# Second attentions computed by tiles of destinations, with x and the bias added in PSUM by TensorE

**Profile.** The page is one execution under the profiler, slowest core; times in us unless marked ns, Lnnn a source line. Parts: engine busy times, 40 slices in busy tenths (PEclk is TensorE's granted clock), DMA queues, the critical chain, the costliest instruction groups (busy, mean ns, idle before and its releaser), DMA issues.

```text
span 448.6 us, 6606 instructions
## 1 busy us (share of the span) xinstructions
PE 427.1 (95%) x2539; PEld 373.6 (83%) x2539; DVE 334.1 (74%) x700; ACT 248.6 (55%) x372; POOL 11.2 (2%) x30
## 2 busy tenths in 40 slices
PE   8999999999999999999999998999979999989972
PEld 7888888889889889898899877878868888779962
DVE  6888798795885887977875565875598982654785
ACT  7864874745756647546585421244467753225930
POOL 1000000000000000000000001020000000010001
PEclk9999999999999999999999999999999999999985
DMA  8968758368276383482752052434447420000001
GB/s 293 349 237 255 251 192 296 110 212 249 68 248 209 105 270 118 159 259 80 256 210 72 26 159 73 133 106 140 164 156 241 143 72 0 1 1 1 0 2 70
DMA packets 25279, 67.15 MB, mean 150 GB/s; under 512 B 2144, under 2 KB 2208, under 8 KB 25248
## 3 DMA queue, kind: packets, MB, share of 16 engines
q1 hardware_dynamic: 25104, 66.71, 45.6%
q10 hardware_dynamic: 144, 0.02, 0.0%
HBM read 65.94 MB, written 0.79 MB: 149 GB/s over the span
## 4 chain that ended last, share of the span: by engine, by line
PE 83%; DVE 10%; ACT 3%; issue 2%; POOL 1%; POOLq 0%; DVEq 0%
PE heads_ps L1299 25%; PE acc_ps L1327 24%; PE heads_ps L1408 11%; PE acc_ps L1351 4%; PE acc_ps L1299 3%; PE misc_ps L1358 2%; PE misc_ps L1437 2%; PE misc_ps L1378 2%; DVE stats L926 1%; PE heads_ps L1444 1%; DVE w_lo L808 1%; PE acc_ps L1549 1%; PE heads_ps L1641 1%; DVE product L855 1%; DVE z L1027 1%
## 5 line engine op out<-in xcount | busy, mean ns | idle before, releaser
L808 DVE TENSOR_TENSOR w_lo<-w_raw,w_hi 128x2304 fp32r<-128x2304 f32 (+1 forms) x48 | 109.4, 2287 | 18.0 <-ACT w_hi L516 17.9
L516 ACT ACTIVATE w_hi<-w_raw 128x2304 fp32r<-128x2304 f32 (+1 forms) x48 | 91.3, 1909 | 17.7 <-PE heads_ps L1299 13.6
L1299 PE MATMUL heads_ps<-w_hi,xt_hi 128*128 128x512 f32 x216 | 63.5, 357 | 0.0
L1299 PE MATMUL heads_ps<-w_hi,xt_lo 128*128 128x512 f32 x216 | 62.1, 351 | 0.0
L1299 PE MATMUL heads_ps<-w_lo,xt_hi 128*128 128x512 f32 x216 | 61.6, 348 | 0.0
L1327 PE MATMUL acc_ps<-w_hi,z_hi 128*128 128x512 f32 x216 | 47.5, 341 | 1.7 <-ACT z_hi L585 1.7
L899 DVE SCALAR_TENSOR_TENSOR z<-heads_ps,bias_one,z 128x256 f32<-128x256 f32 x64 | 27.7, 478 | 25.8 <-ACT z L577 25.8
L1327 PE MATMUL acc_ps<-w_lo,z_hi 128*128 128x512 f32 x216 | 46.5, 337 | 0.0
L1327 PE MATMUL acc_ps<-w_hi,z_lo 128*128 128x512 f32 x216 | 46.4, 337 | 0.0
L572 ACT ACTIVATE z<-heads_ps,bias_neg 128x256 f32<-128x256 f32 x64 | 26.6, 467 | 26.4 <-PE heads_ps L1408 26.4
L1327 PEld LDWEIGHTS acc_ps<-w_lo,z_hi 128*128 128x128 f32 x216 | 36.8, 188 | 4.9
(11 more groups left out here) (196 smaller groups left out, 696.7 us busy)
## 6 DMA issues: line engine op xcount, KB each, us to landing
w_raw<-in_L_gnn_W SPq DMA_DIRECT2D x32, 1152.0 KB, 5.7
w_raw<-in_L_gnn_W SPq DMA_DIRECT2D x16, 768.0 KB, 4.7
homes<-in_L_gnn_a_src SPq DMA_DIRECT2D x9, 384.0 KB, 5.2
homes<-in_L_gnn_a_dst SPq DMA_DIRECT2D x9, 384.0 KB, 6.8
w_raw<-in_L_gnn_W SPq DMA_DIRECT2D x6, 384.0 KB, 6.2
xb<-in_L_gnn_b SPq DMA_DIRECT2D x6, 384.0 KB, 4.9
homes<-in_L_gnn_att_src SPq DMA_DIRECT2D x4, 256.0 KB, 4.3
homes<-in_L_gnn_att_dst SPq DMA_DIRECT2D x4, 256.0 KB, 5.4
```

The costliest lines, as they stand in the source:

```text
L516: act.activation(w_hi[:, u % SLOTS, 0:size], w_raw[:, u % RAWS, 0:size], ACT.Copy).then_inc(split_hi, 1)
L808: dve.tensor_tensor(w_lo[:, j, 0:size], w_raw[:, u % RAWS, 0:size], w_hi[:, j, 0:size].bitcast(F32), ALU.subtract).then_inc(split_lo, 1)
L1299: ins = pe.matmul(to[:, q:q + size], x_part[:, k, tile_k], w_part[:, o + q:o + q + size], start=opens and not (shared and t == 1 and n == ...
```

**Old kernel.**

| what | before |
|---|---|
| median of 3 runs | 449.97 us (449.96 to 450.15) |
| profiled execution: time, span | 450.44 us, 448.6 us |
| granted TensorE clock, mean | 0.984 |
| busy: PE, DVE, ACT | 427.1, 334.1, 248.6 us |
| chain that ended last: PE, DVE, ACT, issue | 83%, 10%, 3%, 2% |
| layer 0's second attention, sum_done 1 to the normalised tile 1 | about 259.0 to 278.8 us |
| layer 2's | about 382.9 to 402.1 us |

**Computes.**

```python
# x: 256 nodes x 768. Each of four layers: x = layernorm(x + layer(x)).
# Layers 0 and 2 are two graph attentions in a row: heads 8 x 768 or 4 x 512, elu,
# and then ONE head of width 768, the "second attention":
h = z @ W2                                      # 256 x 768, summed over all heads of z
alpha_s, alpha_d = (h * a_src).sum(-1), (h * a_dst).sum(-1)
e = leaky_relu(alpha_s[src] + alpha_d[dst], 0.2)
e = exp(e - segment_max(e, dst)[dst])
alpha = e / (segment_sum(e, dst)[dst] + 1e-16)
out = segment_sum(h[src] * alpha[:, None], dst) + b
x = layernorm(x + out)
# layer 1: a normalised graph convolution (x @ W, 768 x 768); layer 3: 12 heads of 64
```

**Patch.** In both second attentions: VectorE computes the middle bank's share of tile 1's scores first, then tile 0's, and adds the third bank's share last; ScalarE copies a tile of h once its scores are done (before, tile 0 was copied first). TensorE spreads the source scores as soon as they are there, without the destination scores. Softmax, division, transposes and the split of the attention run by tile of destinations. TensorE starts the banks of the sums with identity times xb in fp32 and adds the messages to them; VectorE's pass that scaled and added is gone, statistics and normalisation read PSUM. Matmuls on zeros: 8, 13 and 10 become 2, 3 and 6. The load of layer 1's bias waits for the sums and not for the pass that is gone.

```diff
-        WARM_START, WARM_SCORES, WARM_SOFTMAX, WARM_NORM = 16, 8, 13, 10
+        WARM_START, WARM_SCORES, WARM_TURN, WARM_NORM = 16, 2, 3, 6
...
             def second_attention(a):                     # ScalarE
-                for t in range(T):
-                    if t:
-                        act.wait_ge(scores_ready, 2 * T * (a + 1))
-                    act.wait_ge(sum_done, T * (a // (H0 + 1)) + t + 1)
-                    act.activation(h_hi[:, h_home(a), t, :], acc_ps[:, t * D:(t + 1) * D], ACT.Copy)
-                exps(a)
-                copy_attention(a)
+                def high_sum(t):
+                    act.wait_ge(scores_ready, 2 * T * a + 2 * t + 2)
+                    act.activation(h_hi[:, h_home(a), t, :], acc_ps[:, t * D:(t + 1) * D], ACT.Copy)
+                high_sum(0)
+                for d in range(T):
+                    act.wait_ge(logit_masked, a * T + d + 1)
+                    act.activation(logit[:, d, :], logit[:, d, :], ACT.Prelu, bias=score_dst[:, d:d + 1],
+                                   alpha=NEG_SLOPE).then_inc(rectified, 1)
+                    act.wait_ge(tile_max_ready, n + d + 1)
+                    act.wait_ge(rectified, a * T + d + 1)
+                    act.activation(expd[:, d, :], logit[:, d, :], ACT.Exp, bias=neg_max[:, d:d + 1])
+                    if d == 0:
+                        high_sum(1)
+                for d in range(T):
+                    act.wait_ge(tile_attn_turned, n + d + 1)
+                    act.activation(at_hi[:, :, d * P:(d + 1) * P], second_turned(d), ACT.Copy)
...
+            def second_scores(a):                        # VectorE
+                dve.wait_ge(sum_done, T * n + 1)
+                for e in range(2):
+                    dve.tensor_tensor_reduce(product[:, e, shared], acc_ps[:, D:2 * BANK], vectors[:, e, shared],
+                                             1.0, 0.0, ALU.mult, ALU.add, part_score[:, e:e + 1])
+                for e, score in enumerate((score_src, score_dst)):
+                    dve.tensor_tensor_reduce(product[:, e, :], acc_ps[:, 0:D], vectors[:, e, :],
+                                             1.0, 0.0, ALU.mult, ALU.add, score[:, 0:1])
+                h_low(a, 0)
+                dve.wait_ge(sum_done, T * (n + 1))
+                for e, score in enumerate((score_src, score_dst)):
+                    dve.tensor_tensor_reduce(product[:, e, rest], acc_ps[:, 2 * BANK:3 * BANK], vectors[:, e, rest],
+                                             1.0, part_score[:, e:e + 1], ALU.mult, ALU.add, score[:, 1:2])
...
             def second_softmax(a, masks):
-                scores(a, D, 0); h_low(a, 0); scores(a, D, 1)
-                softmax_max(a, masks)
-                h_low(a, 1)
-                softmax_count(a, masks)
-                at_low(a)
+                for d in range(T):
+                    # masked logits and their maximum, neg_top, neg_max of tile d alone
+                tile_weights(0)      # times counts, denominator, reciprocal, division: one tile
+                h_low(a, 1)
+                tile_weights(1)
+                for d in range(T):
+                    dve.tensor_tensor(at_lo[:, :, cols], second_turned(d), at_hi[:, :, cols].bitcast(F32),
+                                      ALU.subtract)
...
-            def second_norm(l, a):
+            def second_norm(l):
                 for t in range(T):
                     for c in range(2):
-                        norm_piece(l, t, c, lambda t, q, ps: dve.scalar_tensor_tensor(
-                            y[:, t, q], ps, rdenom[:, t:t + 1], xb[:, t, q], ALU.mult, ALU.add))
+                        dve.wait_ge(out_done, 2 * (T * l + t) + c + 1)
+                        moments(t, c, whole(t))          # whole(t): tile t in heads_ps
+                        if (t, c) == (1, 0) and l == 0:
+                            scaled_norm(0)
                     variance(l, t)
-                for t in range(T):
-                    normalise(l, t)
+                if l:
+                    scaled_norm(0)
+                scaled_norm(1)
...
             def spread_scores(a):
-                pe.wait_ge(scores_ready, (a + 1) * 2 * T)
+                pe.wait_ge(scores_ready, (a + 1) * 2 * T - 1)
...
             def second_attention(l, a):                  # TensorE
-                keep_warm(heads_ps[:, 0:BANK], WARM_SCORES)
+                add_x(0, 1)                              # identity x xb, fp32, start=True
+                pe.wait_ge(h_lo_ready, T * parts_of(a) + 1)
+                keep_warm(acc_ps[:, 0:BANK], WARM_SCORES)
                 spread_scores(a)
-                keep_warm(heads_ps[:, 0:BANK], WARM_SOFTMAX)
-                pe.wait_ge(exp_counted, a + 1)
-                turn(attn).then_inc(attn_turned, 1)
-                pe.wait_ge(at_ready, a + 1)
-                pe.wait_ge(h_lo_ready, T * (parts_of(a) + 1))
-                # per t, per piece: h_hi x at_hi, h_lo x at_hi, h_hi x at_lo
+                add_x(0, 0); add_x(1, 0); add_x(1, 1)
+                turn_tile_of(0)
+                keep_warm(acc_ps[:, 0:BANK], WARM_TURN)
+                pe.wait_ge(tile_at_ready, n + 1)
+                for c in range(2):
+                    add_messages(0, c, h_hi, at_hi, range(T))
+                for c in range(2):
+                    add_messages(0, c, h_lo, at_hi, (0,))
+                turn_tile_of(1)
+                pe.wait_ge(h_lo_ready, T * (parts_of(a) + 1))
+                for c in range(2):
+                    add_messages(0, c, h_lo, at_hi, (1,))
+                pe.wait_ge(tile_at_lo_ready, n + 1)
+                for c in range(2):
+                    add_messages(0, c, h_hi, at_lo, range(T), last=True)
+                pe.wait_ge(tile_at_ready, n + 2)
+                for c in range(2):
+                    add_messages(1, c, h_hi, at_hi, range(T))
+                    add_messages(1, c, h_lo, at_hi, range(T))
+                    if c == 0:
+                        pe.wait_ge(tile_at_lo_ready, n + 2)
+                    add_messages(1, c, h_hi, at_lo, range(T), last=True)
...
             def load_bias(l, b):
-                if l:
-                    sp.wait_ge(y_ready, 2 * T * l)
+                if l == 1:
+                    sp.wait_ge(out_done, 2 * T)
+                elif l == 2:
+                    sp.wait_ge(y_ready, 2 * T)
```

More of the change, by code:

```diff
@@ L123, in gnn_kernel @@
         att_vec = homes[:, 4 * T * D:6 * T * D].rearrange("p (b e d) -> p b e d", b=2, e=2)
+        seconds = [H0, H0 + H2 + 1]
         parted = [*range(2, H0 + 1), H0 + H2 + 1]
@@ L148, in gnn_kernel @@
         rdenom = sb("rdenom", [P, T])
+        part_score = sb("part_score", [P, 2])
         with nc.sbuf_tensor("at", [P, T, N], F32) as at:
@@ L271, in gnn_kernel @@
         exp_counted = sem("exp_counted")
+        part_scored = sem("part_scored")
+        tile_scaled = sem("tile_scaled")
+        tile_max_ready = sem("tile_max_ready")
+        tile_counted = sem("tile_counted")
+        tile_rdenom_ready = sem("tile_rdenom_ready")
+        tile_weighted = sem("tile_weighted")
+        tile_attn_turned = sem("tile_attn_turned")
+        tile_at_ready = sem("tile_at_ready")
+        tile_at_lo_ready = sem("tile_at_lo_ready")
         rdenom_ready = sem("rdenom_ready")
@@ L378, in h_home, with heads_to, second_turned @@
             return (a if a < H0 else a - H0 - 1) % 2
+        def heads_to(a):
+            return a + 1 if a < H0 else a
+        def second_turned(d):
+            ps = misc_ps[:, 0:N] if d == 0 else acc_ps[:, 0:N]
+            return ps.rearrange("p (s n) -> p s n", s=T)
         def parts_of(a):
@@ L533, in exps @@
                                    alpha=NEG_SLOPE).then_inc(rectified, 1)
-                act.wait_ge(max_ready, a + 1)
+                act.wait_ge(max_ready, heads_to(a))
                 for d in range(T):
@@ L558, in copy_attention @@
             def copy_attention(a):
-                act.wait_ge(attn_turned, a + 1)
+                act.wait_ge(attn_turned, heads_to(a))
                 to = at_hi if a in parted else at
@@ L604, in second_attention @@
             def second_attention(a):
-                for t in range(T):
-                    if t:
-                        act.wait_ge(scores_ready, 2 * T * (a + 1))
-                    act.wait_ge(sum_done, T * (a // (H0 + 1)) + t + 1)
+                n = T * seconds.index(a)
+                def high_sum(t):
+                    act.wait_ge(scores_ready, 2 * T * a + 2 * t + 2)
                     act.activation(h_hi[:, h_home(a), t, :], acc_ps[:, t * D:(t + 1) * D], ACT.Copy)\
                         .then_inc(h_copied, 1)
-                exps(a)
-                copy_attention(a)
+                high_sum(0)
[5 more added lines that the diff above has]
+                    act.wait_ge(rectified, a * T + d + 1)
+                    act.activation(expd[:, d, :], logit[:, d, :], ACT.Exp, bias=neg_max[:, d:d + 1])\
```

(152 more changed lines are left out.)

**Effect.** New time over old: 0.9878, so faster.

| what | before | changed |
|---|---|---|
| median | 450.06 us (4 runs, 449.96 to 450.79) | 444.73 us (4 runs, 444.40 to 444.95) |
| ratio, 95% interval | | 0.9878 (0.986 to 0.9895) |
| span of the profiled execution | 448.6 us | 443.2 us |
| layer 0: end of the sums (third bank) to the end of layer 1's first matmul | 263.15 to 282.88: 19.73 us | 263.32 to 280.32: 17.00 us |
| layer 2: end of the middle bank to layer 3's first matmul | 382.87 to 403.09: 20.22 us | 380.19 to 398.41: 18.22 us |

The four stages account for the 5.4 us of the span: 2.73, 2.00, 0.12 and 0.72 us, less 0.17 us that the changed kernel was later at the first mark. A stage is counted from its mark: the end of the third bank of the sums in layer 0, the end of the middle bank in layer 2.

What follows compares the result with a forecast made beforehand. TensorE was taken to bound the whole kernel, but VectorE, ScalarE and GpSimd in turn the two second attentions. 449.97 - 2.9 (layer 0) - 2.3 (layer 2) = 444.8, with handovers 445.2 us, range 443.4 to 447.2.

Steps and rivals of the forecast that it cites:

- Its main argument: Both second attentions: VectorE, ScalarE and GpSimd in turn hold the end, so savings on that chain arrive nearly whole.
- The first masked row 1.0 us earlier in layer 0, 0.5 in layer 2: Start of the second attentions' softmax: about 264.9 us against 265.88 in layer 0, about 0.5 us before 389.18 in layer 2.
- That exposed copy: Layer 2's second attention: the copy of tile 0 now follows its scores, which exposes about 0.8 us.
- Layer 0 won 2.9 us, layer 2 won 2.3: Layer 1's first matmul ends near 280.0 us instead of 282.9; layer 2's last normalisation near 399.8 instead of 402.1.
- x and bias take TensorE about 1.4 us per attention: Additions of xb as fp32 columns, about 1.4 us per attention by the 24 matmuls' rate, mostly falling into TensorE's waits.
- The sum of 444.8, raised to 445.2 for handovers: Whole kernel: 449.97 less 2.9 and 2.3 gives 444.8 us; extra handovers between engines allowed for, 445.2 us.
- The other side: Messages of the second attentions: clock falls to 1.2 GHz, some 4 us each double, end near 453 us; slower 0.06.

**Why the prediction was right, and where a step was off.**

The prediction was 445.2 us (443.4 to 447.2), measured 444.73 against 450.06, faster. Its main argument was that in the two second attentions the engines hold each other in turn, TensorE filling time with zeros, so what the change takes off that chain reaches the end nearly whole. That held. Counted from the moment the sums are complete (in layer 0 the third bank, in layer 2 the middle one) to the end of layer 1's first matmul and to layer 3's first matmul, the two attentions with their layer norms took 19.73 and 20.22 us before and 17.00 and 18.22 after; the 99.99 us between the two became 99.87, so nothing was given back. A second profile of the changed kernel had 16.99 and 18.22.

The main cause of the gain is VectorE's pass that added x and bias ahead of the layer norm's statistics, now done by TensorE in waits. With such a pass put back on VectorE, and TensorE kept busy with zeros so that its clock held, the kernel took 447.79 us, on a chip where the changed kernel took 444.85 and the one before 450.31: 2.9 of the 5.5 us won there. About 0.3 us of this are the zeros put in to keep the clock; the adding itself made the two stages 0.95 and 1.64 us longer, 2.6 us together. In that kernel's profile VectorE's adding passes of 0.70 and 0.33 us per tile stand on the chain in front of the statistics; with the change they are gone. The second cause is the work by tiles of destinations: with the softmax, the transposes and the split done for both tiles together, the two stages took 0.96 and 1.17 us more, 2.1 us together. The third is that TensorE spreads the source scores over the partitions while VectorE computes the destination scores. Before, the first masked row of the softmax started 0.87 us behind the last score; with the scores of tile 1 computed in the same two passes as before, but the spread waiting for the source scores alone, it started right behind it.

Three things stood against these. The normalisation of 768 columns now reads PSUM and takes 1.08 us, where it took 0.68 from SBUF. The Trainium skill, "VectorE: DVE Perf Modes", section "Why PSUM operands drop a tier", says that any operand in PSUM costs a pass VectorE's mode of two reads on one tensor, and an fp32 pass then runs at the plain rate; the trace agrees with 1.08 against 0.68 us. The reciprocal and the division by the denominators now stand ahead of the transposes, where before the reciprocal ran beside them and the division was part of the pass behind the messages: 0.58 us on the chain in each of the two layers. And the early piece of the scores cost time.

Step by step:

- **The first masked row 1.0 us earlier in layer 0, 0.5 in layer 2.** Over-sized: 265.88 became 265.26, 0.62 us; counted from the end of the sums it is 0.79 us in layer 0 and 0.27 in layer 2. The step rested on two things: fewer columns of scores behind the third bank, and a spread that needs only the source scores. The spread brought the row forward; the early piece did not. With the scores of tile 1 in one pass again the row came as early in layer 0 and 0.48 us earlier in layer 2. A piece moved ahead is free only if the engine would idle there; in layer 2 VectorE is the one behind, and its idle 0.88 us come later, in the wait for ScalarE's copy, whatever is done before. That exposed copy, which the prediction counted as new, was no loss: before, VectorE waited for a copy too, its first score pass starting 0.98 us behind the end of the middle bank.
- **Layer 0 won 2.9 us, layer 2 won 2.3.** By the stages it is 2.73 and 2.00. The shortfall is mostly that of the masked row: in layer 0 it came 0.36 us behind its forecast time (265.26 and not 264.9), and every later point kept the distance: tile 0 was normalised at 274.61 where 274.3 was said, tile 1 at 277.40 where 277.1 was said, and the matmul ended at 280.32 where 280.0 was said. The six zeros ahead of that matmul cost nothing: without them it started 0.28 us earlier and ended no earlier, as its second half waits for tile 1.
- **x and bias take TensorE about 1.4 us per attention.** Too low by nearly half. The 24 rows of layer 1's first matmul, from which the rate was taken, are 12 matmuls, as the trace writes an fp32 matmul as two rows. The 1,536 columns cost about 2.6 us per attention (0.43 us for each 256). It did no harm only because most of it fell into a wait: TensorE still had 0.57 us left before tile 0's transposes.
- **The sum of 444.8, raised to 445.2 for handovers.** Nothing had to be raised, and that the time came so near to the sum is partly luck. The two stages gave 4.7 us where 5.2 were forecast. The measured 5.3 us hold another 0.7 us from a place the prediction didn't look at: layer 3's last 28 matmul rows took 6.24 us at a granted clock of 0.50 before and 4.97 us at 0.66 after.
- **The other side: with fewer zeros the clock falls during the messages, 453 us.** The kind of risk was real, the place was not. With no zeros at all the messages of both layers ran at a clock of 1.00, but in the profiled execution (452.8 us) it fell in the wait between layer 2's messages and layer 3, whose first 44 matmul rows then took 9.39 instead of 4.95 us. The change shortens that wait, because the statistics no longer wait for VectorE's adds: between the end of TensorE's work behind the messages and the first transposes of x there were 2.49 us before (398.22 to 400.71) and 1.41 after (394.93 to 396.34), filled with ten matmuls on zeros before and six after.

What stays open: how much of the 0.7 us in layer 3 belongs to the change. A second profile of the same changed kernel had those 28 rows in 3.34 us at a clock of 1.00, so it moves by more than its own size. No run changes the number of zeros in the kernel before; its trace bounds what they held: in layer 0 the denominators were done at 268.61 and the chain has zeros up to the transposes at 268.88, so 0.3 us per layer at most. As an estimate from these single profiles, the adds (2.6), the tiles (2.1) and the earlier masked row (0.8 and 0.3), less the division (0.6 in each layer), come to 4.6 us against the 4.7 measured in the two stages; the terms were read one by one, and no run shows that they add up.

**What to carry to other kernels.**

Where engines hand a small problem back and forth, count what stands between the last matmul and the next one: an elementwise add of something known early (a residual, a bias) can be the first matmul of the accumulation, in a wait of TensorE, and the statistics can then read PSUM directly, at the price of slower passes (1.08 instead of 0.68 us for the normalisation here). Let each handover wait for the one operand that it needs: the spread of the source scores, hidden under the next pass, was worth more than splitting the scores. Splitting work into tiles pays if the second tile's steps really run under the first one's; a split that only moves a piece ahead of a wait pays if the engine is idle there, so look at each place of use by itself. Judge filler matmuls by the wait in front of the longest run of small matmuls behind them, and by several executions, since one profile can miss the fall.

**What the runs showed of the hardware.**

- A fall of the clock was paid behind the wait, not in it. With x and bias added by VectorE, TensorE was busy for 1.98 of 3.94 us ahead of layer 3, and the next 44 rows of small matmuls took 9.39 us; with ten more matmuls on zeros in that wait they took 5.15 at a clock of 1.00. Over the whole time this was 3.6 us in the medians.
- The place of the fall is not fixed. The changed kernel ran its last 28 matmul rows once in 4.97 us at a clock of 0.66 and once in 3.34 us at 1.00; without zeros, ten executions lay between 444.59 and 452.8 us. The Trainium skill, "TensorE: Matmul & The Clock Gate", section "What's actually happening", says of a kernel's start that the number of slow matmuls differs from run to run; these runs show the like towards the other end of a kernel.
- An fp32 matmul against the identity cost 0.43 us per 256 columns at a granted clock of 1.00 and two rows in the trace, while an fp32r matmul of 512 columns followed the last after 0.23 us: adding through TensorE in fp32 was nearly four times the price per column. Here it paid because it fell into waits.
